# Moving the list work of a flow-sampling kernel between tiles and passes

### What is the reference?

```python
center = jnp.einsum('nchw,oc->nohw', feature, w_center)
step = jax.nn.relu(jnp.einsum('nchw,oc->nohw', feature, w_step))
prob = jax.nn.sigmoid(jnp.einsum('nchw,oc->nohw', feature, w_prob))
offset = jnp.transpose(center * step, (0, 2, 3, 1))
th = jnp.minimum(jnp.round(gh[None] + offset[..., 0]), h - 1)
tw = jnp.minimum(jnp.round(gw[None] + offset[..., 1]), w - 1)
tgt = jnp.mod((th * w + tw).reshape(n, h * w).astype(jnp.int32), h * w)
sample = jax.vmap(lambda idx: grid_flat.at[idx].set(grid_flat))(tgt)
sampled = grid_sample_bilinear(feature, to_grid(sample))
proped = sampled * prob + feature * (1.0 - prob)
return feature * prob + proped * (1.0 - prob)     # n=4, c=64, h=w=400, float32
```

### What does the change do?

The first pair's list is made over tiles 0 to 23 of the second pair. Each pair has two fixed near rounds that each see three of the six groups (600 elements); the first one is made at tile 45 of the pair's own first pass. A third and later rounds see all 1250 elements; their number comes from a count of what the fixed rounds leave. The far list has a count and a transfer of counts of its own. After the second pair's first pass a new function orders its list with the loads of the last pass's first tiles, and the closing rounds of that list stand behind tile 0 of the last pass.

```diff
-FIRST_ROUNDS = 2
-LEAST_ROUNDS = 3
+SLICES = ((0, 3), (3, 6))
+STATIC = len(SLICES)
+SPARE = PAIRS * STATIC
+FIRST_ROUND_AT = GROUP * (SLICES[0][1] + 2) + 5
...
-        o3_slots = [obuf[:, k, :] for k in range(2)] + [first_only[:, 0:tile_n]]
+        o3_slots = [obuf[:, 1, :], obuf[:, 0, :], first_only[:, 0:tile_n]]
...
 # SyncE
+            def last_drain():
+                last = PAIRS - 1
+                for t in range(XRING - 1):
+                    sp.wait_ge(s_tm, (ALL - XRING + t + 1) * MIXED + 1)
+                    load3(t)
+                load_group(last, GROUPS)
+                store_rows(ALL - 1)
+                sp.wait_ge(s_tp, ALL)
+                load3(XRING - 1)
+                store_steps(last, GROUPS - 1, N_MAIN)
+                load_windows(last, GROUPS - 2, N_MAIN)
+                sp.wait_ge(s_done2, 1)
+                load3_rows(0)
+                store_steps(last, GROUPS, N_TAIL)
+                store_best(last, GROUPS - 2, N_MAIN)
+                load_windows(last, GROUPS - 1, N_MAIN)
+                load3_rows(1)
+                store_best(last, GROUPS - 1, N_MAIN)
+                load_windows(last, GROUPS, N_TAIL)
+                load3_rows(2)
+                store_best(last, GROUPS, N_TAIL)
...
 # VectorE
+                    if t == FIRST_ROUND_AT:
+                        near_round(p, 0, p * STATIC, *SLICES[0])
+                if p == 1:
+                    early_drain(t)
+
+            def early_drain(t):
+                parts, nears = targets(0), near(0)
                 if t == 0:
                     parts[2](GROUPS - 1, N_MAIN)
+                if t == 2:
                     parts[3](GROUPS - 1, N_MAIN)
-                if t == 1:
+                if t == 4:
                     parts[0](GROUPS, N_TAIL)
                     parts[1](GROUPS, N_TAIL)
-                if t == 2:
+                if t == 6:
                     parts[2](GROUPS, N_TAIL)
                     parts[3](GROUPS, N_TAIL)
+                    far_counts(0)
                 if t == 8:
+                    set_far_rounds(0)
+                    far_items(0)
+                if t == 13:
+                    nears[0](GROUPS - 2, N_MAIN)
+                if t == 14:
+                    nears[1](GROUPS - 2, N_MAIN)
+                if t == 16:
+                    nears[0](GROUPS - 1, N_MAIN)
+                    nears[1](GROUPS - 1, N_MAIN)
+                if t == 21:
                     nears[0](GROUPS, N_TAIL)
                     nears[1](GROUPS, N_TAIL)
-                    total_counts(p)
-                if p and t == 9:
-                    dve.wait_ge(s_done2, p)
-                if t in (9, 10):
-                    near_round(p, t - 9, t - 9)
-                if t == 11:
-                    set_rounds(p)
-                    far_items(p)
-                if t == 12:
-                    near_items(p)
+                    near_counts(0)
+                if t == 22:
+                    near_round(0, 1, 1, *SLICES[1])
+                if t == 23:
+                    set_near_rounds(0)
+                    near_items(0)
+
+            def last_drain():
+                p = PAIRS - 1
+                parts, nears = targets(p), near(p)
+                parts[2](GROUPS - 1, N_MAIN)
+                parts[3](GROUPS - 1, N_MAIN)
+                for part in parts:
+                    part(GROUPS, N_TAIL)
+                far_counts(p)
+                for part in nears:
+                    part(GROUPS - 2, N_MAIN)
+                set_far_rounds(p)
+                far_items(p)
+                for part in nears:
+                    part(GROUPS - 1, N_MAIN)
+                near_round(p, 1, p * STATIC + 1, *SLICES[1])
+                for part in nears:
+                    part(GROUPS, N_TAIL)
+                near_counts(p)
+
+            def finish_list(t):
+                if t == 0:
+                    set_near_rounds(PAIRS - 1)
+                    near_items(PAIRS - 1)
+                    dve.wait_ge(s_table, (GROUPS + 1) * 16 * PAIRS)
...
+            def near_counts(p):
+                first, size = SLICES[0]
+                own.done(nc.vector.tensor_reduce(
+                    left[:, :, 0:STATIC], counts_g[:, 0:PAIR, 0:GROUPS].rearrange("q b (s k) -> q b s k", k=size - first),
+                    AX.X, ALU.add))
+                own.wait()
+                nc.vector.tensor_scalar(left[:, :, 0:STATIC], left[:, :, 0:STATIC], float(-K8), 0.0, ALU.add, ALU.max)
...
+                nc.vector.tensor_reduce(counts[:, 1, :], left[:, :, :], AX.X, ALU.add).then_inc(s_cnt, 1)
...
 # in near_round
-                do(*[nc.vector.max(kn[:, b, :], per_image(kn_all)[:, b, :]) for b in range(PAIR)])
+                here = per_image(kn_all)[:, :, first * N_MAIN:min(end * N_MAIN, PER)]
+                do(*[nc.vector.max(kn[:, b, :], here[:, b, :]) for b in range(PAIR)])
...
-                   *[nc.vector.match_replace(per_image(kn_all)[:, b, :], kn[:, b, :],
-                                             per_image(kn_all)[:, b, :], 0.0) for b in range(PAIR)])
+                   *[nc.vector.match_replace(here[:, b, :], kn[:, b, :], here[:, b, :], 0.0) for b in range(PAIR)])
...
 # in far_items: the masking moves from ahead of the rivals' transfer to behind its start
-                    for k, a in enumerate((a0, a1)):
-                        for b in range(PAIR):
-                            one = per_image(a)[:, b, :]
-                            stt(one, one, kf[:, k, b:b + 1], one, ALU.not_equal, ALU.mult)
...
                     nc.vector.tensor_copy(itf[:, TABLE, :], t[8])
 
+                    for k, a in enumerate((a0, a1)):
+                        for b in range(PAIR):
+                            one = per_image(a)[:, b, :]
+                            stt(one, one, kf[:, k, b:b + 1], one, ALU.not_equal, ALU.mult)
                     dve.wait_ge(s_all[p], r * 16 + 16)
...
-            for t in range(1, TILES):
-                drain(PAIRS - 1, t)
-            dve.wait_ge(s_table, (GROUPS + 1) * 16 * PAIRS)
+            last_drain()
             for p in range(PAIRS):
-                tiles3(dve, p, stage3(p))
+                tiles3(dve, p, stage3(p), after=None if p else finish_list)
...
 # GpSimd
             for p in range(PAIRS):
-                send_counts(p)
-                pool.wait_ge(s_rounds, p + 1)
+                if p == 0:
+                    rows_stored(TILES)
+                    gather_near(p, 0, 0)
+                send_counts(p, 0)
+                pool.wait_ge(s_rounds, 2 * p + 1)
...
                 send_far(p, n_far)
-                for k in range(FRING):
-                    pool.wait_ge(s_row[k], 32 * len(range(k, TILES * (p + 1), FRING)))
-                gather_near(p, n)
+                send_counts(p, 1)
+                pool.wait_ge(s_rounds, 2 * p + 2)
...
+                rows_stored(TILES * (p + 1))
+                pool.sem_inc(s_nfree[p], 1)
+                for r in range(1 - p, STATIC):
+                    gather_near(p, r, p * STATIC + r)
+                with pool.Fori(STATIC, n) as r:
+                    gather_near(p, r, SPARE)
```

More of the change, by code:

```diff
@@ L143, in build @@
     step_d = nc.dram_tensor("steps", (PAIRS, PAIR, LINE), F32).ap()
-    count_d = nc.dram_tensor("all_counts", (PAIRS, P, 4), F32).ap()
-    near_d = nc.dram_tensor("near_items", (PAIRS, ROUNDS, P, 2 * ITEMS), I32).ap()
-    rows_near_d = nc.dram_tensor("near_rows", (PAIRS, ROUNDS, P, ITEMS * C), F32).ap()
+    count_d = nc.dram_tensor("all_counts", (PAIRS * 2, P, PAIR), F32).ap()
+    near_d = nc.dram_tensor("near_items", (PAIRS, STATIC + ROUNDS, P, 2 * ITEMS), I32).ap()
+    rows_near_d = nc.dram_tensor("near_rows", (PAIRS, STATIC + ROUNDS, P, ITEMS * C), F32).ap()
     rival_d = nc.dram_tensor("all_rivals", (PAIRS, P, 2 * PAIR), F32).ap()
@@ L213, in build @@
         qtail = sb("qtail", [P, 1])
-        counts = sb("counts", [P, 4])
+        counts = sb("counts", [P, 2, PAIR])
+        left = sb("left", [P, PAIR, STATIC + 1])
         counts_g = sb("counts_g", [P, 4, 8])
@@ L220, in build @@
         tmp = sb("tmp", [P, 10, ITEMS])
-        itn = sb("itn", [P, FIRST_ROUNDS + 1, 2, ITEMS], I32)
+        itn = sb("itn", [P, SPARE + 1, 2, ITEMS], I32)
         around = sb("around", [P, PAIR, N_TAIL])
@@ L237, in build @@
         moved = sb("moved", [P, ITEMS * C])
-        count_row = moved[0:1, 0:4 * P]
+        count_row = moved[0:1, 0:PAIR * P]
         moved_far = sb("moved_far", [P, PAIR * C])
@@ L339, in build, with tiles3 @@
         banks = (ps_a[:, 0:2, :], ps_a[:, 2:4, :], ps_b[:, 0:2, :])
-        def tiles3(eng, p, step, lag=0):
+        def tiles3(eng, p, step, lag=0, after=None):
             base = TILES * p
@@ L345, in tiles3 @@
                 step(base + t, t, base + t, None)
+                if after is not None:
+                    after(t)
             with eng.Fori(1, 48 // TURN) as i:
@@ L441, in first_pass @@
```

(125 more changed lines are left out.)

### What did one profiled run look like?

How to read it: one execution, slowest core, us unless ns; L and a number is a source line. 1 busy time by engine, 2 the same in 40 slices (tenths; PEclk the granted TensorE clock), 3 DMA queues, 4 the chain that set the end, 5 groups by cost and what they waited for, 6 DMA issues and landing times.

```text
span 2333.5 us, 27045 instructions
## 1 busy us (share of the span) xinstructions
PE 1804.6 (77%) x9000; PEld 1083.2 (46%) x9000; DVE 1832.0 (79%) x2822; ACT 1221.7 (52%) x1402; POOL 347.9 (15%) x303
## 2 busy tenths in 40 slices
PE   5889898958738789890188888788878888888886
PEld 3455455534425455450055555554445555454444
DVE  5654664489983476358899998999998999999998
ACT  3556555534415546560155555565555666655554
POOL 0000000000024344100156455520000000000000
PEclk9989999978879989995599999999999999999998
DMA  7989999978848999992589999999999999999996
GB/s 277 387 341 412 389 386 410 412 300 310 300 162 321 405 387 398 398 393 80 205 357 423 424 426 425 424 427 430 429 429 411 429 429 429 429 430 430 429 430 282
DMA packets 170233, 874.74 MB, mean 375 GB/s; under 512 B 23199, under 2 KB 77820, under 8 KB 118928
## 3 DMA queue, kind: packets, MB, share of 16 engines
q1 hardware_dynamic: 146160, 698.89, 74.4%
q10 hardware_dynamic: 14400, 163.85, 16.5%
q0 software_dynamic: 9568, 10.68, 1.5%
HBM read 516.95 MB, written 359.56 MB: 376 GB/s over the span
## 4 chain that ended last, share of the span: by engine, by line
DMA 31%; DVE 31%; PE 25%; issue 10%; SPq 2%; ACT 1%; DVEq 0%; POOL 0%; ACTq 0%; POOLq 0%
DMA fbuf<-sampled_rows 15%; DMA ring<-x 15%; PE ps_a L600 6%; DVE obuf L1138 6%; DVE obuf L1130 4%; PE ps_a L571 4%; PE ps_b L607 4%; PE ps_b L541 3%; DVE first_only L1138 3%; PE ps_a L551 3%; DVE zbuf L724 2%; PE ps_b L571 2%; DVE zbuf L718 2%; DVE first_only L1130 2%; PE ps_b L551 2%
## 5 line engine op out<-in xcount | busy, mean ns | idle before, releaser
L600 PE MATMUL ps_a<-ident,fbuf 128*128 128x128 f32 x2500 | 381.9, 295 | 302.8 <-DMA fbuf<-sampled_rows 162.3
L607 PE MATMUL ps_b<-ring,w_gt 128*128 128x400 f32 x1600 | 599.2, 521 | 5.1 <-ACT zbuf L677 5.0
L677 ACT ACTIVATE zbuf<-ps_b 128x800 f32<-128x800 f32 x400 | 329.2, 823 | 488.6 <-PE ps_b L607 479.6
L600 PEld LDWEIGHTS ps_a<-ident,fbuf 128*128 128x128 f32 x2500 | 288.2, 148 | 430.5 <-DVE obuf L1130 214.5
L607 PEld LDWEIGHTS ps_b<-ring,w_gt 128*128 128x128 f32 x1600 | 300.8, 198 | 251.8 <-ACT zbuf L677 87.1
L680 ACT ACTIVATE zbuf<-zbuf,mhalf 128x800 f32<-128x800 f32 x400 | 385.1, 963 | 13.0
L1130 DVE TENSOR_TENSOR obuf<-ps_a,ring 128x640 f32<-128x640 f32 x335 | 263.4, 819 | 38.8 <-PE ps_a L600 23.2
L658 ACT COPY fbuf<-ps_a 128x1024 f32<-128x1024 f32 x200 | 199.4, 1015 | 132.8 <-PE ps_a L571 132.8
L571 PE MATMUL ps_a<-first_only,mix 128*128 128x512 f32 x532 | 252.9, 608 | 0.0
L1138 DVE SCALAR_TENSOR_TENSOR obuf<-zbuf,obuf 128x3200 f32<-128x3200 f32 x67 | 234.0, 3492 | 6.8
L551 PE MATMUL ps_a<-ident,ring 128*128 128x128 f32 x1226 | 188.9, 283 | 63.9 <-DVE rest L730 63.9
(11 more groups left out here) (184 smaller groups left out, 1755.6 us busy)
## 6 DMA issues: line engine op xcount, KB each, us to landing
ring<-x SPq DMA_DIRECT2D x200, 1600.0 KB, 18.4
fbuf<-sampled_rows SPq DMA_DIRECT2D x100, 1600.0 KB, 24.0
sampled_rows<-fbuf SPq DMA_DIRECT2D x100, 1536.0 KB, 9.2
out<-obuf ACTq DMA_DIRECT2D x67, 1600.0 KB, 11.7
out<-first_only ACTq DMA_DIRECT2D x33, 1600.0 KB, 11.7
products<-first_only SPq DMA_DIRECT2D x96, 200.0 KB
first_only<-products SPq DMA_DIRECT2D x48, 200.0 KB, 6.8
obuf<-steps SPq DMA_DIRECT2D x24, 303.0 KB
```

The costliest lines, as they stand in the source:

```text
L600: mm = pe.transpose(flat[:, r * P:(r + 1) * P], sampled[:, j * PART + r, :], ident[:, :])
L607: mm = pe.matmul(ps_b[:, (j % 2) * 2 + h, 0:W], w_gt[:, :], f[:, j * HALF + h, :], start=True, stop=True)
L677: nc.scalar.activation(rows, ps_b[:, (j % 2) * 2:(j % 2) * 2 + HALF, 0:W], ACT.Sigmoid).then_inc(s_sg, 1)
```

### How fast was the old version?

| what | value |
|---|---|
| time, median of 3 | 2332.26 us |
| the profiled execution: its time / its span | 2335.07 us / 2333.5 us |
| VectorE / TensorE / ScalarE / GpSimd busy | 79% / 77% / 52% / 15% |
| data moved, mean rate | 874.74 MB, 375 GB/s |
| VectorE's last operation of the first pass (tile copy, line 738) | 1052.62 us |
| VectorE's first operation of the last pass (line 1130) | 1165.63 us |
| VectorE in the last pass, 1166 to 2333 us | busy 1083.02 of 1167 us, at 416 GB/s |

### Faster or slower?

Change in run time: -2.5%.

The changed kernel takes 2275.54 us (median of 4 runs, 2274.32 to 2277.49), against 2332.41 us for the kernel before (4 runs): a ratio of 0.9754, 95% interval 0.9739 to 0.977, or 57 us less. The profiled execution took 2274.32 us with a span of 2272.7 us, 60.8 us under the span of before. That is 4 us more than the medians differ by, as the profiled execution of before (2335.07 us) was a long one and this one is the shortest.

What follows compares the result with a forecast made beforehand. VectorE was taken to set the pace in both stretches: 2332 less 30 us (second pair's first pass) and 16 us (gap before the last pass) gives 2286, stated as 2288 us, 8 in 10 within 2268 to 2314 us.

Steps and rivals of the forecast that it cites:

- 30 us won where the second pair's first pass opens: Second pair's first pass: net 30 us saved, from tiles 0 to 12 about 52 us shorter and 22 us given back.
- 16 us won ahead of the last pass: Gap before the last pass: about 24 us saved, some 8 us given back by two counts with round trips, net 16 us.
- Tiles 0 to 12 about 52 us shorter: Second pair's first pass: moving list work to tiles with spare VectorE time shortens tiles 0 to 12 by about 52 us.
- Give back 22 us at tiles 16 and 23: Second pair's first pass: tiles 16 and 23 get more than 8.75 us of work and give back 22 us.
- The third round merely moves: Gap before the last pass: the third round merely moves behind tile 0; no saving was counted for it.
- The last pass: Last pass itself: claimed to be unchanged and to shift whole.
- The forecast's way to be slower: Tiles 12 to 24: loads don't smooth the spread, 82 us of list work adds to transfers, ending at 2348 us; slower 0.07.

### Why was the prediction right, and which term was off?

The forecast was 2288 us as the sum of 30 us won where the second pair's first pass opens and 16 us won ahead of the last pass; measured are 2275.5 us, with 40.0 and 18.6 us in the trace. The direction, the two places and the mechanism of the gain held; one term, what is given back behind tile 12, was forecast too large.

**The main cause.** VectorE was the limit in the second pair's tiles 0 to 12, because the whole list of the first pair stood there on top of these tiles' own corrections of image rows (45.0 of VectorE's 83.9 us between 510 and 600 us), while in later tiles it had time to spare (busy 43.4 of the 105 us from 705 us on). From 497 to 710 us it waited for TensorE for 6.1 us in all, so TensorE, at a mean granted clock of 0.76 in the middle of that, was not what held it up. Before the change 12 tiles took 195 us there, and the next 12 took 105 us. With the list's work moved to tiles up to 23, and one round to the pass before, the second pair's first pass takes 515.2 us instead of 555.2. Put back into tiles 0 to 12, with everything else left as changed, the same list gives 539.4 us for that pass and 2299.85 us for the kernel: 24 of the 40 us are its place. The other 16 come from its being shorter in that stretch (a round fewer, 600 elements scanned instead of 1250, masking under a wait); those three were not run apart.

**"Tiles 0 to 12 about 52 us shorter": right.** The lead at tile 12 is 51.5 us, of which 2.2 were there before the pair began. Tiles 0 to 8 together won nothing, though: tiles 0 to 7 won 16 us, and the far list, which now stands ahead of tile 8's copy, makes that tile 29 us long and takes them back. All of it was won in tiles 9 to 12, which took 90 us before and 40 us after.

**"Give back 22 us at tiles 16 and 23": the step that missed.** It counted every microsecond of work beyond 8.75 us in a tile as lost. Tile 16 gave nothing back for good: it came late, VectorE went through the next one in 3.9 us without a wait, and the lead was 50 us again. What lay ready in the buffers evened that tile out, it seems; no run changed the number of buffers. Tile 23 holds the near count, the third round and another group's work, with a wait of 7.75 us for that group's windows (4.39 us before); the count's trip is not waited for there. It lost 14.2 us, but by tile 26 the lead was 48.1 us. At the end of the pass it is 42.2 us. So 9 us were given back, not 22; these 13 us are about as much as forecast and result differ, and the other two misses about cancel (tiles 0 to 12 won 49.3 us of their own and not 52, the gap 18.6 and not 16).

Of these 9 us about 6 went behind tile 26, where VectorE's work is as before but for one round at tile 45, and that tile lost 0.3 us. From tile 25 to its end the pass takes 220.9 us before, 224.7 after, and 217.4 with the list back in tiles 0 to 12; GpSimd is busy 57.8, 88.8 and 42.9 us of these. Its gathers, which come later when the list does, may be the cause, but no run tests it.

An experiment shows that a round need not cost its length. The first pair's first round, 6.0 us long, was taken out of tile 45 of its own pass and put into tile 15 of the second pair's. The first pair's pass ended at 495.3 us with the round and without it. At tile 15 this kernel led the changed one by 3.0 us both before and behind the round, and at tile 44 still by 2.3 us.

**Ahead of the last pass: right in size.** VectorE reaches tile 0 of the last pass 83.1 us after the first pass's end instead of 113.0, and then spends 11.3 us more up to tile 1, on the near count and the third round. The terms are seen in the trace: a near round gone to tile 45 (with it back in the gap the stretch grew by 6.2 us), the other round down from 8.7 to 6.0 us by halved scans, the far wait down from 5.98 to 0.39 us with the masking under it, the waits of 4.04 and 2.81 us for the windows gone, and two new waits of 1.86 and 2.87 us, which are absent where the last pass's loads are issued behind the list.

**"The third round merely moves": not quite.** With the closing rounds ahead of tile 0 the kernel takes 2280.7 us, 5 us more, because the near count's trip lies open for 6.3 us, where tile 0 of the last pass otherwise covers it.

**What the forecast left out: the early loads.** Before the change the first loads of the last pass landed while VectorE still made rounds and the far list: SyncE issued them from 1112.5 us on, and the last pass began at 1165.6 us. With the loads issued behind the shorter list, tile 0 waited 21.8 us, the kernel took 2288.7 us, and 15.8 of the 18.6 us were gone. They are the condition of the gain rather than a gain of their own: what had hidden them was what was taken away.

**The last pass** was said to shift whole, and did: 1155.6 us before and 1155.5 after from its tile 1 on. Both of its limits were left as they were: VectorE's three steps, 4.18 + 3.49 + 3.49 = 11.2 us a tile, and transfers at 424 to 430 GB/s in most slices. The Trainium skill (SBUF — State Buffer, section "SBUF: two separate sides") gives about 436 GB/s as the peak of the transfers' own ports; the slices agree, since none is above it.

**The forecast's way to be slower** (the list's work adding to the transfers' time all through tiles 12 to 24) did not happen: tiles 13 to 22 took 86.9 us, before 88.7.

### What carries over to other kernels?

Work that one engine does beside a pipelined stream costs only where the engine has no time to spare in that stretch: count, tile by tile, its own work against the stream's pace, and move the side work to tiles with room; single overfull tiles can matter less than their sum says (here 9 us of 22), which is what full buffers ahead of them would do. When work is taken out of a gap, look for what it was hiding, and start that earlier too. A small trip through DRAM belongs where few transfers run, or with enough work under it for its slow case.

### What did the runs show of the hardware?

How long a small trip to DRAM and back takes went with what else ran. The rivals' trip (store by GpSimd, then a broadcast back to all partitions) took 7.1 and 7.2 us in stretches at 22 to 36 GB/s in all, and 12.9 us at tile 8, where transfers had been at 347 GB/s up to then; there the masking hid 5.8 us and as much was still waited for. For the first leg alone GpSimd waited 1.73 us before and 7.72 us after:

```profile
671.84 0.56 POOL L1219 DMA_DIRECT2D first_only<-all_rivals  x1 [1.73 <-DMA all_rivals<-rival]
```

```profile
603.17 0.56 POOL L1310 DMA_DIRECT2D first_only<-all_rivals  x1 [7.72 <-DMA all_rivals<-rival]
```

A second pair of runs differs in the transfers beside the trip. GpSimd's store of the near counts at the end of the second list was waited for 3.47 us in the changed kernel (0 GB/s from 1094 to 1098 us), and 7.57 us where the last pass's loads had just been issued behind that list (293 GB/s from 1086 to 1095 us).

The Trainium skill (DMA: Bandwidth & Descriptors, section "Anatomy of one DMA — SWDGE (gpsimd) path") puts the fixed cost of a transfer at about 2 us, nearly constant. The quiet leg agrees; the one among busy transfers is four times that, and here the measurement decides. The Trainium skill (DMA: Bandwidth & Descriptors, section "Issuing engines are not separate DMA queues") says that transfers of all issuing engines end up on the same 16 DMA engines; a small one held up by large ones of another engine's queue agrees with that, though no run here varied the queue.

In the last pass some of GpSimd's indirect gathers took 3.1 to 3.9 us instead of 1.0. They lie over VectorE's long operations, of which each reads two tiles of SBUF (1122.52 to 1126.08 us and 1126.11 to 1129.60 us):

```profile
1122.56 1.00 POOL L1327 DMA_INDIRECT moved<-sampled_rows,pin  x1 [0.30 <-issue]
1123.86 3.09 POOL L1327 DMA_INDIRECT moved<-sampled_rows,pin  x1 [0.30 <-issue]
1127.25 3.22 POOL L1327 DMA_INDIRECT moved<-sampled_rows,pin  x1 [0.30 <-issue]
1130.78 1.00 POOL L1327 DMA_INDIRECT moved<-sampled_rows,pin  x1 [0.30 <-issue]
```

The long ones start while such an operation runs and end 0.9 us after it does; the one that starts together with it (1122.56) takes 1.00 us. That VectorE's second input is the reason is not shown. GpSimd has 0% of the chain that ended last in this profile, so it cost nothing that shows.
